# Sparse attention's threshold search: the count of one tile in sixteen on VectorE instead of ScalarE

## The chip, the cores and the metric

One core of a Trainium2 chip runs the whole kernel as one program. Its engines are TensorE (PE), VectorE (DVE), ScalarE (ACT), GpSimd (POOL) and SyncE (SP, which issues the DMAs). The metric is the device time of one execution in microseconds; lower is better.

## The reference

A batch of 8 sequences of 512 tokens with 128 features goes through two transformer layers. Each is a modulated layer norm, an attention, another norm, and a mixture of experts. The change lies in the attention of the second layer, which is sparse: per row of scores the 51 largest are kept, the others become zero (not minus infinity), and the softmax runs over all of them.

```python
scores = jnp.einsum('bhqd,bhkd->bhqk', Q, K) / np.sqrt(d)
k_keep = int(s * (1.0 - SPARSITY))
vals, idx = jax.lax.top_k(scores, k_keep)
sparse = jnp.zeros((n, s), scores.dtype).at[rows, idx.reshape(n, k_keep)].set(vals.reshape(n, k_keep)).reshape(b, H, s, s)
attn = jax.nn.softmax(sparse, axis=-1)
out = jnp.einsum('bhqk,bhkd->bhqd', attn, V)
```

## The kernel before, in words

The kernel runs its phases one after another. The one that matters, `search_attention` (L840), finds for each row the threshold between the 51st and the 52nd score without sorting. A group is four heads of one sequence: 16 tiles of 128 queries by 512 keys. There are 32 groups, and a step `g` is a pipeline over five of them. In step `g`:

- the scores of group `g` are made by PE (`cb`, L1129) and copied to SBUF by VectorE with their row maximum (`copy`, L1224);
- the thresholds of group `g-1` are searched: four rounds, in each of which ScalarE counts, for each of the 16 tiles, how many scores lie above the threshold of their row (L1194: the Sign of score plus `nt`, the negated threshold, summed over the row into `cs`), and POOL moves the threshold by the count (L1057 to L1066). A round has two halves of 8 tiles, and POOL's update of one half runs while ScalarE counts the other;
- group `g-2` is finished: VectorE takes, among the scores below the threshold, the eight largest (`below` and `eight`, L1235 and L1242) and picks the exact one by its rank (L1353 to L1379);
- group `g-3` is computed again, with keys on the partitions: PE makes the masked score `g_p` (L1148), VectorE compares it with zero (`masks`, L1308, output `drop`), PE makes `h_p` from scores and mask (L1157, L1158), ScalarE takes its exponential `w` (L1201), and PE multiplies by the values (`values`, L1114 and L1117);
- the output of group `g-4` is normalised by VectorE (`finish`).

Each step has 16 slots, numbered 0 to 15, and every engine has its own hand-written order over them; semaphores tie the orders together. In slot `s` ScalarE issues four signs, numbers `4s` to `4s+3` of the 64 of a step, and then one exponential, that of mask `s-2`. VectorE handles `FINALS[s]` tiles (one or two in slots 1 to 12, none in 13, 14, 15 and 0), each with `below`, `eight` and `copy`, and then one mask. Behind slot 12 it runs the selection chain, then the mask of slot 13, `finish`, the masks of slots 14 and 15, and a copy of the turned statistics (L1388). There is one buffer each for `g_p` and `h_p`, so PE makes the next `g_p` only after the mask of the last one.

At the end of a step POOL, after the 64th count, runs a closing chain on all 16 tiles (L1081 to L1089): the error of the count, the rounded count, and `fail`, which marks rows whose count is too far off. PE, in slot 0 of the next step, sums these flags over the partitions (L1135); VectorE reads the sums (L1333, L1334), computes `largest` (L1340), loads the flag into a register and branches (L1346). Without a failed row it takes a short path; with one it takes a long path that repeats the selection for the tile. The branch stands ahead of the first `below`.

Of the kernel before, what the change touches and what calls it, by code (L numbers as in the profile page):

```python
# [7 lines left out]
ALU = mybir.AluOpType  # L8
# [831 lines left out]
def search_attention(nc, m, a):  # L840
# [13 lines left out]
    with ExitStack() as c:  # L854
# [20 lines left out]
        low = sb("low", [P, 2, TILES])  # L875
        junk = sb("junk", [P, 2, S], BF16)
        one = sb("one", [P, 1])
        flags = sb("flags", [1, 1 + TILES], mybir.dt.int32)
# [26 lines left out]
        (s_load, s_init, s_ld0, s_ld1, s_vld0, s_vld1, s_kl0, s_kl1, s_st0, s_st1, s_cu, s_cf0, s_cf1, s_cnt, s_big, s_nt, s_po, s_cfin, s_du, s_df0, s_df1, s_flag, s_fin, s_top,  # L905
         s_sel, s_sp, s_fl, s_hp, s_gp, s_exp, s_mk, s_pv, s_u, s_f, s_tok, s_pass, s_pass2, s_pass3, s_split2) = map(sem, (
             "load", "init", "ld0", "ld1", "vld0", "vld1", "kl0", "kl1", "st0", "st1", "cu", "cf0", "cf1", "cnt", "big", "nt", "po", "cfin", "du", "df0", "df1", "flag", "fin", "top",
             "sel", "sp", "fl", "hp", "gp", "exp", "mk", "pv", "u", "f", "tok", "pass", "pass2", "pass3", "split"))

# [71 lines left out]
        with nc.Block() as blk:  # L981
# [48 lines left out]
            def _(pool):  # L1030
                pool.memset(one[:, :], 1.0).then_inc(s_init, 1)
                def emit(g, r, batch):
                    n = [0]
                    base = 37 * (g - 1) + 1
                    par = (r - 1) % 2
# [12 lines left out]
                    for s in range(SLOTS):  # L1048
                        if counts(g) and s and s % 2 == 0 and s // 2 - 1 < 2 * (ROUNDS - 1):
# [3 lines left out]
                            at = slice(8 * group, 8 * group + 8)  # L1053
                            wait(pool, s_cnt, 64 * (g - 1) + 8 * (block + 1))
                            wait(pool, s_po, base + n[0])
                            pool.sem_inc(s_pass, 1)
                            did(pool.tensor_scalar(err[:, at], cs[:, par, rnd, at], 0.5, S / 2 - AIM, ALU.mult, ALU.add))  # L1057
                            wait_own()
# [16 lines left out]
                    if counts(g):  # L1075

                        wait(pool, s_cnt, 64 * g)
                        wait(pool, s_po, base + n[0])
                        wait(pool, s_nt, 7 * (g - 1) + 7)
                        pool.sem_inc(s_pass, 1)  # L1080
                        did(pool.tensor_scalar(err[:, :], cs[:, par, ROUNDS - 1, :], 0.5, S / 2 - AIM, ALU.mult, ALU.add))  # L1081
                        did(pool.tensor_scalar(low[:, par, :], nt[:, par, :], 0.0, None, ALU.is_ge))
                        did(pool.tensor_scalar(count[:, par, :], cs[:, par, ROUNDS - 1, :], 0.5, S / 2 + 0.25, ALU.mult, ALU.add))
                        did(pool.tensor_scalar(ext[:, par, :, 0], nt[:, par, :], -1.0, None, ALU.mult))
                        wait_own()
                        did(pool.tensor_tensor(sq[:, :], err[:, :], err[:, :], ALU.mult))
                        did(pool.tensor_scalar(count[:, par, :], count[:, par, :], ROUNDER, -ROUNDER, ALU.add, ALU.add))
                        wait_own()
                        did(pool.tensor_scalar(fail[:, par, :], sq[:, :], 12.96, None, ALU.is_gt), s_cfin)  # L1089
                        if g_last(g):  # L1090
                            n[0] += 1
                        assert n[0] == 37, n[0]

# [86 lines left out]
            def _(act):  # L1180
                def emit(g, r, batch):
                    for s in range(SLOTS):
                        if counts(g):
                            for n in range(4 * s, 4 * s + 4):
                                rnd, group = n // 16, n // 8 % 2
                                col = 8 * group + n % 8
                                p, at = (r - 1) % 2, 64 * (g - 1) + n
                                if n % 8 == 0:
                                    wait(act, s_nt, 7 * (g - 1) + 1 + (2 * (rnd - 1) + group + 1 if rnd else 0))
                                if n in (0, 8):  # L1190
                                    for k in range(2):
                                        wait(act, s_cf[k], TILES // 2 * (g - 1) + 4 * (group + 1))
                                wait(act, s_cnt, at - 1)
                                act.activation(junk[:, n % 2, :], score[:, p, col, :], ACT.Sign, bias=nt[:, p, col:col + 1],  # L1194
                                               accum_out=cs[:, p, rnd, col:col + 1]).then_inc(s_cnt, 1)
# [15 lines left out]
            def _(dve):  # L1211
# [15 lines left out]
                def middle(g, r, batch, general):  # L1227
# [44 lines left out]
                    for s in range(1, 13):  # L1272
# [21 lines left out]
                        if s == SUMS_AT and ends(g):  # L1294
                            sums(g)
                        masks(g, s)
                    if not general:
                        eight(TILES - 1)
                        dve.sem_inc(s_top, TOPS * TILES)

                def masks(g, s):
                    back, k = unit(s)
# [7 lines left out]
                def emit(g, r, batch):  # L1310
                    q = r % 2
                    masks(g, 0)
                    if not finals(g):
                        tile = 0
                        for s in range(1, 13):
                            for _ in range(FINALS[s] if scores(g) else 0):
                                copy(g, q, tile)
                                tile += 1
                            if s == SUMS_AT and ends(g):
                                sums(g)  # L1320
                            masks(g, s)
                    if finals(g):
# [56 lines left out]
                        dve.tensor_tensor(pt[2], sr, pt[1], ALU.subtract).then_inc(s_sp, 1)  # L1379
                    masks(g, 13)  # L1380
                    if ends(g):
                        finish(g, r, batch)
                    masks(g, 14)
                    masks(g, 15)
                    if finals(g):
# [743 lines left out]
```

## Time and profile before

| what | value |
|---|---|
| median of 3 runs | 3855.84 us (3852.09 to 3858.14) |
| profiled execution, its own time | 3852.68 us |
| its span, first to last instruction | 3850.9 us |
| busy over the span | PE 2834.1, DVE 2482.8, ACT 2441.5, POOL 418.3 us |
| signs of the search on ScalarE (L1194) | 2048, in 1097.5 to 2948.2 us |
| reads of their accumulators | 2048 |
| flag readings (L1340), one a step | 32, in 1146.5 to 2953.1 us |

The span is the profile's; the execution's own time is 1.8 us longer. Busy time counts instructions of an engine that ran; two instructions that follow each other overlap by a few hundredths to tenths of a microsecond, so that the distance of their starts is shorter than their duration. "issue" as a releaser means that the engine waited for nothing that the profile shows, as in a branch. A step is found in the trace by its `largest` (L1340).

### The profile page before, as it was taken

How to read it: one execution, taken by the hardware profiler on the slowest of the kernel's cores; microseconds unless marked ns; L12 is line 12 of the kernel's file. 1: busy time of each engine (PE TensorE's matmuls, PEld its weight loads, DVE VectorE, ACT ScalarE, POOL GpSimd, SP SyncE). 2: the span in 40 equal slices, each digit the busy share in tenths (PEclk: the TensorE clock that was granted, in tenths of full speed). 3: DMA queues.
4: the chain of work that ended last, by engine and by line, in shares of the span. 5: the costliest groups of instructions: out<-in, count | busy, mean ns of one | idle time of the engine just before them, and what ended most of it. 6: DMA issues, size and time to landing. Idle time of an engine off the chain costs nothing. (4 is left out here: it accounts for less than half of the span.)

```text
span 3850.9 us, 64395 instructions
## 1 busy us (share of the span) xinstructions
PE 2834.1 (74%) x16047; PEld 1143.5 (30%) x16047; DVE 2482.8 (64%) x5487; ACT 2441.5 (63%) x5574; POOL 418.3 (11%) x1498
## 2 busy tenths in 40 slices
PE   6888887997725777777757677675676755988877
PEld 4665665775500111111111111111111231222234
DVE  3455553334527877877868778777787435677755
ACT  2444333332369999999969999997896232566630
POOL 0000000001012222221212222211121010000000
PEclk8888888998655555555555555555555666899998
DMA  1000000001730010010000100100000043111100
GB/s 54 2 2 2 2 2 23 1 0 31 240 89 20 26 31 24 22 31 26 19 23 24 31 26 19 31 26 20 26 16 22 2 148 111 42 48 47 44 12 22
DMA packets 132815, 133.35 MB, mean 35 GB/s; under 512 B 16872, under 2 KB 115464, under 8 KB 132432
## 3 DMA queue, kind: packets, MB, share of 16 engines
q1 hardware_dynamic: 132432, 129.49, 11.6%
q14 instruction: 296, 2.42, 0.2%
q8 instruction: 87, 1.43, 0.2%
HBM read 73.73 MB, written 54.53 MB: 33 GB/s over the span
## 5 line engine op out<-in xcount | busy, mean ns | idle before, releaser
L1194 ACT ACTIVATE se_junk<-se_score,se_nt 128x512 bf16<-128x512 f32 x2048 | 1450.8, 719 | 50.2 <-DVE se_score L1224 37.8
L1148 PE MATMUL se_g_p<-se_stack_q,se_stack_k 54*128 54x512 bf16 x512 | 296.9, 580 | 374.9 <-DVE se_drop L1308 373.3
L1308 DVE TENSOR_SCALAR se_drop<-se_g_p 128x512 bf16<-128x512 f32 x512 | 351.3, 686 | 172.0 <-PE se_g_p L1148 164.5
L1235 DVE SCALAR_TENSOR_TENSOR se_work<-se_score,se_ext 128x512 f32<-128x512 f32 x512 | 381.0, 744 | 116.2 <-issue 113.5
L1201 ACT ACTIVATE se_w<-se_h_p 128x512 f32<-128x512 f32 x512 | 303.5, 593 | 215.7 <-PE se_h_p L1158 215.2
L1618 DVE TENSOR_REDUCE dn_stat<-dn_s_p 128x1 f32<-128x512 f32 x512 | 324.1, 684 | 132.2 <-PE dn_s_p L1560 129.1
L1194 ACT ACTIVATION_READ_ACCUMULATOR se_junk<-se_score,se_nt 128x1 f32 x2048 | 408.7, 200 | 0.0
L1224 DVE TENSOR_SCALAR_CACHE_REDUCE se_score<-se_cb 128x512 f32<-128x512 f32 x512 | 345.2, 677 | 94.3 <-PE se_cb L1129 65.8
L1242 DVE MAX8 se_ext<-se_work 128x8 f32<-128x512 f32 x512 | 351.8, 687 | 4.7
L1598 ACT ACTIVATE dn_e<-dn_h_p 128x1024 f32<-128x1024 f32 x256 | 252.3, 1023 | 146.9 <-PE dn_h_p L1551 143.4
L1129 PE MATMUL se_cb<-se_score_k,se_score_q 48*128 48x512 bf16 x512 | 278.4, 587 | 82.3 <-DVE se_score L1224 49.9
L1157 PE MATMUL se_h_p<-se_drop,se_neg_i 128*128 128x512 bf16 x512 | 297.2, 580 | 44.5 <-ACT se_w L1201 43.7
L1158 PE MATMUL se_h_p<-se_stack_q,se_stack_k 54*128 54x512 bf16 x512 | 294.3, 575 | 0.0
L1560 PE MATMUL dn_s_p<-dn_stack_k,dn_stack_q 48*128 48x512 bf16 x512 | 194.6, 416 | 95.5 <-DVE dn_stat L1618 57.4
L1114 PE MATMUL se_u_p<-se_w,se_vq 128*32 128x512 f32 x1024 | 246.6, 1057 | 0.7 <-ACT se_w L1201 0.7
L1148 PEld LDWEIGHTS se_g_p<-se_stack_q,se_stack_k 54*128 54x128 bf16 x512 | 52.4, 102 | 645.1 <-DVE se_drop L1308 585.2
L1880 ACT ACTIVATE ge_act<-ge_up_p 128x1024 f32<-128x1024 f32 x64 | 65.5, 1024 | 147.6 <-PE ge_up_p L1836 147.5
L1057 POOL TENSOR_SCALAR se_err<-se_cs 128x8 f32<-128x8 f32 x192 | 48.6, 253 | 995.3 <-ACT se_junk L1194 995.3
L1539 PE MATMUL dn_u_p<-dn_e,dn_vq 128*32 128x512 f32 x1024 | 145.0, 640 | 7.1 <-ACT dn_e L1598 7.1
L1978 DVE SCALAR_TENSOR_TENSOR ge_acc<-ge_out_p,ge_share,ge_acc 128x128 f32<-128x128 f32 x224 | 64.7, 343 | 117.0 <-PE ge_out_p L1849 117.0
L1157 PEld LDWEIGHTS se_h_p<-se_drop,se_neg_i 128*128 128x128 bf16 x512 | 53.0, 104 | 286.9 <-issue 161.6
L515 DVE TENSOR_TENSOR wa_sc<-wa_sp,wa_qrstd 128x384 f32<-128x384 f32 x64 | 32.7, 553 | 156.0 <-PE wa_sp L402 156.0
(304 smaller groups left out, 4251.8 us busy)
## 6 DMA issues: line engine op xcount, KB each, us to landing
parts<-ps_part SPq DMA_DIRECT2D x144, 128.0 KB, 2.3
se_stack_k<-parts SPq DMA_DIRECT2D x128, 96.0 KB, 2.7
parts<-pd_part SPq DMA_DIRECT2D x96, 128.0 KB, 2.4
v_store<-ps_v SPq DMA_DIRECT2D x8, 1024.0 KB, 4.5
se_vq<-v_store SPq DMA_DIRECT2D x32, 256.0 KB, 2.7
v_store<-pd_v SPq DMA_DIRECT2D x8, 1024.0 KB, 4.9
dn_vq<-v_store SPq DMA_DIRECT2D x32, 256.0 KB, 2.6
se_score_q<-parts SPq DMA_DIRECT2D x64, 96.0 KB, 2.3
```

Source lines behind the costliest of these rows:

```text
L1129: pe.matmul(cb[:, tile % 2, :], score_q[rows_of(i), r % 2, i // 2, t * P:(t + 1) * P], score_k[rows_of(i), r % 2, i // 2, :], start=True, ...
L1148: pe.matmul(g_p[:, :], stack_k[rows_of(i, STAT), q, SIDE_MASK, i // 2, at], stack_q[rows_of(i, STAT), q, i // 2, :], start=True, stop=True ...
L1157: pe.matmul(h_p[:, :], neg_i[:, :], drop[:, ch % 2, i, :], start=True, stop=False)
L1158: pe.matmul(h_p[:, :], stack_k[rows_of(i, STAT), q, SIDE_EXP, i // 2, at], stack_q[rows_of(i, STAT), q, i // 2, :], start=False, stop=True ...
L1194: act.activation(junk[:, n % 2, :], score[:, p, col, :], ACT.Sign, bias=nt[:, p, col:col + 1], accum_out=cs[:, p, rnd, col:col + 1]).then_ ...
L1201: act.activation(w[:, ch % 2, i, :], h_p[:, :], ACT.Exp).then_inc(s_exp, 1)
L1224: dve.tensor_scalar(score[:, p, j, :], cb[:, j % 2, :], 1.0, LOW, ALU.mult, ALU.max, accum_out=rmax[:, p, j:j + 1]).then_inc(s_cf[j % 2], 1)
L1235: dve.scalar_tensor_tensor(work[:, j % 2, :], score[:, q, j, :], ext[:, q, j, 0:1], score[:, q, j, :], ALU.is_lt, ALU.mult).then_inc(s_fin, 1)
L1242: dve.max(ext[:, q, j, 1:9], work[:, j % 2, :]).then_inc(s_fin, 1)
L1308: dve.tensor_scalar(drop[:, ch % 2, i, :], g_p[:, :], 0.0, None, ALU.is_lt).then_inc(s_mk, 1)
L1598: act.activation(e[:, ch % 2, 2 * p:2 * p + 2, :], h_p[:, s % 2, :, :], ACT.Exp).then_inc(s_exp, 1)
L1618: dve.tensor_reduce(stat[:, r % 2, t, i:i + 1], s_p[:, n % 2, :], AX.X, ALU.max, negate=True).then_inc(s_max[n % 2], 1)
```

## The change

In each round the count of tile 15, the last of the sixteen, moves from ScalarE to VectorE. ScalarE leaves it out (60 signs a step instead of 64). VectorE, in slots 3, 7, 11 and 15 and ahead of the slot's mask, turns the sign of the threshold column (`level`, one element per partition), waits for that operation's own end, and compares the tile's 512 scores with it, summing the result into the same place of `cs`. Its sum is a count, where ScalarE's is a sum of signs, so POOL converts tile 15's column by an operation of its own: one more in each update of a round's second half and two more in the closing chain. POOL waits for a second semaphore, `s_dcnt`, at these places. Line numbers from here on are those of the changed kernel where rows of it are shown: L1317 is `level`, L1320 the count, L1328 the mask, L1235 the copy, L1246 `below`, L1253 `eight`.

```diff
+        level = sb("level", [P, 1])
+        junk_d = sb("junk_d", [P, S], BF16)
...
+         s_sel, s_sp, s_fl, s_hp, s_gp, s_exp, s_mk, s_pv, s_u, s_f, s_tok, s_pass, s_pass2, s_pass3, s_split2, s_level, s_dcnt) = map(sem, (
...
-                            wait(pool, s_cnt, 64 * (g - 1) + 8 * (block + 1))
+                            wait(pool, s_cnt, 60 * (g - 1) + 8 * (block + 1) - (block + 1) // 2)
+                            wait(pool, s_dcnt, 4 * (g - 1) + (rnd + 1 if group else 0))
...
-                            did(pool.tensor_scalar(err[:, at], cs[:, par, rnd, at], 0.5, S / 2 - AIM, ALU.mult, ALU.add))
+                            signs = slice(8 * group, 8 * group + 8 - group)
+                            did(pool.tensor_scalar(err[:, signs], cs[:, par, rnd, signs], 0.5, S / 2 - AIM, ALU.mult, ALU.add))
+                            if group:
+                                did(pool.tensor_scalar(err[:, 15:16], cs[:, par, rnd, 15:16], 1.0, -AIM, ALU.mult, ALU.add))
...
-                        wait(pool, s_cnt, 64 * g)
+                        wait(pool, s_cnt, 60 * g)
+                        wait(pool, s_dcnt, 4 * g)
...
-                        did(pool.tensor_scalar(err[:, :], cs[:, par, ROUNDS - 1, :], 0.5, S / 2 - AIM, ALU.mult, ALU.add))
+                        did(pool.tensor_scalar(err[:, 0:15], cs[:, par, ROUNDS - 1, 0:15], 0.5, S / 2 - AIM, ALU.mult, ALU.add))
+                        did(pool.tensor_scalar(err[:, 15:16], cs[:, par, ROUNDS - 1, 15:16], 1.0, -AIM, ALU.mult, ALU.add))
                         did(pool.tensor_scalar(low[:, par, :], nt[:, par, :], 0.0, None, ALU.is_ge))
-                        did(pool.tensor_scalar(count[:, par, :], cs[:, par, ROUNDS - 1, :], 0.5, S / 2 + 0.25, ALU.mult, ALU.add))
+                        did(pool.tensor_scalar(count[:, par, 0:15], cs[:, par, ROUNDS - 1, 0:15], 0.5, S / 2 + 0.25, ALU.mult, ALU.add))
+                        did(pool.tensor_scalar(count[:, par, 15:16], cs[:, par, ROUNDS - 1, 15:16], 1.0, 0.25, ALU.mult, ALU.add))
...
-                                p, at = (r - 1) % 2, 64 * (g - 1) + n
+                                p, at = (r - 1) % 2, 60 * (g - 1) + n - n // 16
+                                if col == 15:
+                                    continue
...
-                        masks(g, s)
+                        masks(g, s, r)
...
-                def masks(g, s):
+                def masks(g, s, r):
+                    if counts(g) and s % 4 == 3:
+                        rnd, p = s // 4, (r - 1) % 2
+                        wait(dve, s_nt, 7 * (g - 1) + 1 + 2 * rnd)
+                        wait(dve, s_dcnt, 4 * (g - 1) + rnd)
+                        dve.tensor_scalar(level[:, :], nt[:, p, 15:16], -1.0, None, ALU.mult).then_inc(s_level, 1)
+                        wait(dve, s_level, 4 * (g - 1) + rnd + 1)
+                        wait(dve, s_cf[1], TILES // 2 * g)
+                        dve.tensor_scalar(junk_d[:, :], score[:, p, 15, :], level[:, 0:1], 0.0, ALU.is_ge, ALU.add,
+                                          accum_out=cs[:, p, rnd, 15:16]).then_inc(s_dcnt, 1)
```

The call `masks(g, s, r)` replaces `masks(g, s)` in all six places, in the short and the long path alike.

VectorE in slot 11, inside the loop over the sequences, before (`se_drop` is the mask):

```order
L1235 SCALAR_TENSOR_TENSOR se_work<-se_score,se_ext 128x512
L1242 MAX se_ext<-se_work 128x8
L278 REGISTER_ALU x2
L1224 TENSOR_SCALAR se_score,se_rmax<-se_cb 128x512
L278 REGISTER_ALU
L1308 TENSOR_SCALAR se_drop<-se_g_p 128x512
L278 REGISTER_ALU
```

and now:

```order
L1246 SCALAR_TENSOR_TENSOR se_work<-se_score,se_ext 128x512
L1253 MAX se_ext<-se_work 128x8
L278 REGISTER_ALU x2
L1235 TENSOR_SCALAR se_score,se_rmax<-se_cb 128x512
L278 REGISTER_ALU
L1317 TENSOR_SCALAR se_level<-se_nt 128x1
L278 REGISTER_ALU
L1320 TENSOR_SCALAR se_junk_d,se_cs<-se_score,se_level 128x512
L278 REGISTER_ALU
L1328 TENSOR_SCALAR se_drop<-se_g_p 128x512
L278 REGISTER_ALU
```

The negation and the count stand between the slot's copy and its mask. Slots 3 and 7 read alike.

VectorE in slots 14 and 15, in the same loop, before (`attn` is the last operation of `finish`, `se_statT` the copy of the statistics):

```order
L1429 TENSOR_TENSOR attn<-se_tot,se_zr 128x4x32
L278 REGISTER_ALU
L1308 TENSOR_SCALAR se_drop<-se_g_p 128x512
L278 REGISTER_ALU
L1308 TENSOR_SCALAR se_drop<-se_g_p 128x512
L278 REGISTER_ALU
L278 ISA
L1388 COPY se_statT<-se_db 24x512
```

and now:

```order
L1449 TENSOR_TENSOR attn<-se_tot,se_zr 128x4x32
L278 REGISTER_ALU
L1328 TENSOR_SCALAR se_drop<-se_g_p 128x512
L278 ISA x2
L1317 TENSOR_SCALAR se_level<-se_nt 128x1
L278 REGISTER_ALU x2
L1320 TENSOR_SCALAR se_junk_d,se_cs<-se_score,se_level 128x512
L278 REGISTER_ALU
L1328 TENSOR_SCALAR se_drop<-se_g_p 128x512
L278 REGISTER_ALU
L278 ISA
L1408 COPY se_statT<-se_db 24x512
```

The fourth count stands between the masks of slots 14 and 15.

POOL's closing chain, in the same loop, before (`se_err` is the error of the count, `se_fail` the flag):

```order
L1081 TENSOR_SCALAR se_err<-se_cs 128x16
L1082 TENSOR_SCALAR se_low<-se_nt 128x16
L1083 TENSOR_SCALAR se_count<-se_cs 128x16
L1084 TENSOR_SCALAR se_ext<-se_nt 128x16
L278 REGISTER_ALU
L1086 TENSOR_TENSOR se_sq<-se_err 128x16
L1087 TENSOR_SCALAR se_count<-se_count 128x16
L278 REGISTER_ALU
L1089 TENSOR_SCALAR se_fail<-se_sq 128x16
```

and now:

```order
L1088 TENSOR_SCALAR se_err<-se_cs 128x15
L1089 TENSOR_SCALAR se_err<-se_cs 128x1
L1090 TENSOR_SCALAR se_low<-se_nt 128x16
L1091 TENSOR_SCALAR se_count<-se_cs 128x15
L1092 TENSOR_SCALAR se_count<-se_cs 128x1
L1093 TENSOR_SCALAR se_ext<-se_nt 128x16
L278 REGISTER_ALU
L1095 TENSOR_TENSOR se_sq<-se_err 128x16
L1096 TENSOR_SCALAR se_count<-se_count 128x16
L278 REGISTER_ALU
L1098 TENSOR_SCALAR se_fail<-se_sq 128x16
```

Two operations on a single column have been added ahead of `fail`.

## Rows read from the trace of the kernel before

**Rows 1.** The page's first part: busy us, share of the span, instructions of each engine

```profile
PE 2834.1 (74%) x16047; PEld 1143.5 (30%) x16047; DVE 2482.8 (64%) x5487; ACT 2441.5 (63%) x5574; POOL 418.3 (11%) x1498
```

**Rows 2.** One line's view, L1340: count, ns min/median/max, first and last start us

```profile
L1340 DVE TENSOR_TENSOR se_largest<-se_rmax,mean x32: 174/176/177, 1146.5 to 2953.1; 128x16 f32<-128x16 f32 x32
```

**Rows 3.** Busy time by stretch: PE, PEld, DVE, ACT, POOL, granted clock, DMA share, GB/s

```profile
1097.00:1146.50 49.50, 14.79 (x29) 2.59 (x29) 16.38 (x52) 48.59 (x137) 9.36 (x45) 0.50 0.15 37
1146.50:1191.30 44.80, 10.31 (x25) 2.03 (x24) 33.17 (x78) 44.77 (x127) 12.50 (x45) 0.50 0.03 10
2187.30:2244.50 57.20, 41.70 (x132) 9.13 (x128) 46.18 (x103) 54.44 (x150) 12.33 (x45) 0.56 0.09 27
2643.60:2727.90 84.30, 43.07 (x132) 9.23 (x128) 58.65 (x124) 55.34 (x150) 11.06 (x45) 0.52 0.07 18
2898.20:2953.10 54.90, 34.03 (x113) 7.26 (x112) 37.43 (x71) 50.41 (x137) 11.62 (x43) 0.59 0.07 19
```

**Rows 4.** VectorE's waits, 2191.3 to 2234.1 us: us in total, times, longest

```profile
DVE se_score L1224 <- PE se_cb L1129: 1.0, 1, 1.0
DVE se_score L1224 <- DVE se_work L1235: 0.3, 1, 0.3
```

**Rows 5.** Timeline of VectorE: start us, us, what [idle before <-releaser]

```profile
2191.38 0.75 DVE L1235 SCALAR_TENSOR_TENSOR se_work<-se_score,se_ext 128x512 f32<-128x512 f32 x1 [3.93 <-issue]
...
2212.12 0.67 DVE L1224 TENSOR_SCALAR_CACHE_REDUCE se_score<-se_cb 128x512 f32<-128x512 f32 x1
...
2212.72 0.68 DVE L1308 TENSOR_SCALAR se_drop<-se_g_p 128x512 bf16<-128x512 f32 x1
...
2234.05 0.69 DVE L1308 TENSOR_SCALAR se_drop<-se_g_p 128x512 bf16<-128x512 f32 x1
...
2237.25 0.69 DVE L1308 TENSOR_SCALAR se_drop<-se_g_p 128x512 bf16<-128x512 f32 x1 [0.19 <-DVE attn L1429]
2238.64 0.69 DVE L1308 TENSOR_SCALAR se_drop<-se_g_p 128x512 bf16<-128x512 f32 x1 [0.70 <-PE se_g_p L1148]
...
2248.27 0.75 DVE L1235 SCALAR_TENSOR_TENSOR se_work<-se_score,se_ext 128x512 f32<-128x512 f32 x1 [3.59 <-issue]
```

**Rows 6.** Timeline of ScalarE in the same step

```profile
2199.96 0.60 ACT L1201 ACTIVATE se_w<-se_h_p 128x512 f32<-128x512 f32 x1 [1.00 <-PE se_h_p L1158]
...
2236.34 0.20 ACT L1194 ACTIVATION_READ_ACCUMULATOR se_junk<-se_score,se_nt 128x1 f32 x1
2236.60 0.60 ACT L1201 ACTIVATE se_w<-se_h_p 128x512 f32<-128x512 f32 x1
2237.09 0.71 ACT L1194 ACTIVATE se_junk<-se_score,se_nt 128x512 bf16<-128x512 f32 x1
...
2239.20 0.71 ACT L1194 ACTIVATE se_junk<-se_score,se_nt 128x512 bf16<-128x512 f32 x1
2239.82 0.19 ACT L1194 ACTIVATION_READ_ACCUMULATOR se_junk<-se_score,se_nt 128x1 f32 x1
2239.91 0.58 ACT L1201 ACTIVATE se_w<-se_h_p 128x512 f32<-128x512 f32 x1
```

**Rows 7.** Timeline of POOL, the closing chain of the same step

```profile
2240.23 0.21 POOL L1081 TENSOR_SCALAR se_err<-se_cs 128x16 f32<-128x16 f32 x1 [5.18 <-ACT se_junk L1194]
2240.51 0.25 POOL L1082 TENSOR_SCALAR se_low<-se_nt 128x16 f32<-128x16 f32 x1
...
2242.02 0.26 POOL L1089 TENSOR_SCALAR se_fail<-se_sq 128x16 f32<-128x16 f32 x1 [0.19 <-POOL se_count L1087]
```

**Rows 8.** Timeline of VectorE in the projection, and the view of line L779

```profile
937.95 0.15 DVE L776 TENSOR_SCALAR ps_kbar<-ps_ksum 128x1 f32<-128x1 f32 x1 [14.96 <-ACT ps_qkc L740]
938.14 0.91 DVE L779 TENSOR_SCALAR ps_qkc<-ps_qkc,ps_kbar 128x512 f32<-128x512 f32 x1
...
L779 DVE TENSOR_SCALAR ps_qkc<-ps_qkc,ps_kbar x8: 486/486/925, 938.1 to 1046.6; 128x512 f32<-128x512 f32 x8
```

**Rows 9.** The page's costliest groups: busy us, mean ns of one, idle before

```profile
L1224 DVE TENSOR_SCALAR_CACHE_REDUCE se_score<-se_cb 128x512 f32<-128x512 f32 x512 | 345.2, 677 | 94.3 <-PE se_cb L1129 65.8
```

More of the change, by code:

```diff
@@ L905, in search_attention @@
         (s_load, s_init, s_ld0, s_ld1, s_vld0, s_vld1, s_kl0, s_kl1, s_st0, s_st1, s_cu, s_cf0, s_cf1, s_cnt, s_big, s_nt, s_po, s_cfin, s_du, s_df0, s_df1, s_flag, s_fin, s_top,
-         s_sel, s_sp, s_fl, s_hp, s_gp, s_exp, s_mk, s_pv, s_u, s_f, s_tok, s_pass, s_pass2, s_pass3, s_split2) = map(sem, (
+         s_sel, s_sp, s_fl, s_hp, s_gp, s_exp, s_mk, s_pv, s_u, s_f, s_tok, s_pass, s_pass2, s_pass3, s_split2, s_level, s_dcnt) = map(sem, (
              "load", "init", "ld0", "ld1", "vld0", "vld1", "kl0", "kl1", "st0", "st1", "cu", "cf0", "cf1", "cnt", "big", "nt", "po", "cfin", "du", "df0", "df1", "flag", "fin", "top",
-             "sel", "sp", "fl", "hp", "gp", "exp", "mk", "pv", "u", "f", "tok", "pass", "pass2", "pass3", "split"))
+             "sel", "sp", "fl", "hp", "gp", "exp", "mk", "pv", "u", "f", "tok", "pass", "pass2", "pass3", "split", "level", "dcnt"))
         s_ld, s_kl, s_vld, s_st = (s_ld0, s_ld1), (s_kl0, s_kl1), (s_vld0, s_vld1), (s_st0, s_st1)
@@ L1033, in emit @@
                     n = [0]
-                    base = 37 * (g - 1) + 1
+                    base = 42 * (g - 1) + 1
                     par = (r - 1) % 2
@@ L1091, in emit @@
                             n[0] += 1
-                        assert n[0] == 37, n[0]
+                        assert n[0] == 42, n[0]
                 g_last = lambda g: isinstance(g, int) and g == N
@@ L1193, in emit @@
                                 wait(act, s_cnt, at - 1)
-                                act.activation(junk[:, n % 2, :], score[:, p, col, :], ACT.Sign, bias=nt[:, p, col:col + 1],
+                                act.activation(junk[:, (n - n // 16) % 2, :], score[:, p, col, :], ACT.Sign, bias=nt[:, p, col:col + 1],
                                                accum_out=cs[:, p, rnd, col:col + 1]).then_inc(s_cnt, 1)
@@ L1311, in emit @@
                     q = r % 2
-                    masks(g, 0)
+                    masks(g, 0, r)
                     if not finals(g):
@@ L1320, in emit @@
                                 sums(g)
-                            masks(g, s)
+                            masks(g, s, r)
                     if finals(g):
@@ L1379, in emit @@
                         dve.tensor_tensor(pt[2], sr, pt[1], ALU.subtract).then_inc(s_sp, 1)
-                    masks(g, 13)
+                    masks(g, 13, r)
                     if ends(g):
                         finish(g, r, batch)
-                    masks(g, 14)
-                    masks(g, 15)
+                    masks(g, 14, r)
+                    masks(g, 15, r)
                     if finals(g):
```

## The prediction

> **What bounds the kernel now.** I read the page's busy shares first: ScalarE and VectorE are each busy some 64% of the whole span, and neither stands out [rows 1]. So the sparse search has to be looked at by itself. The flag reading of VectorE (`largest`, L1340) runs once per step, 32 times between 1146.5 and 2953.1 us [rows 2]. The 31 distances between them are, by the table of stretches [rows 3], one of 44.8 us at the start, one of 54.9 us at the end, two of 84.3 us (steps in which a tile failed and VectorE took the long branch), and so 27 ordinary ones of (1806.6 - 44.8 - 54.9 - 2 x 84.3) / 27 = 57.0 us. In an ordinary step ScalarE is busy 54.4 of 57.2 us and VectorE 46.2. Read as shares, this says that ScalarE is the bound and VectorE has 11 us to spare. That reading has to be checked against the waits, because a step is a loop through both engines.
>
> The loop, in the step that begins at 2191.38 us, goes like this [rows 4 to 7]. I call M the start of the first `below` (L1235), after VectorE has read the flags and branched. From M to the mask of slot 13 VectorE works for 42.67 us and waits only 1.3 us of it: 1.0 us once for a score matmul and 0.3 us for itself [rows 4, 5]. The mask of slot 13 starts at 2234.05. The exponential of slot 14, which needs that mask by way of three matmuls, starts 2.55 us later, at 2236.60 [rows 5, 6]. ScalarE had read its accumulator from 2236.34 and would have been ready at 2236.43, since an exponential elsewhere follows that read's start by 0.09 us (2239.82 and 2239.91 [rows 6]). So the two engines reach slot 14 within 0.17 us of each other: **both are bounds**, and ScalarE's last visible wait in the step, 1.0 us at 2199.96, lies in slot 3. Then come the four signs of slot 15; the last accumulator is read by 2240.01. POOL's closing chain runs from 2240.23 to 2242.28 [rows 7], and M of the next step is 2248.27, 5.99 us after it: flag matmul, last mask, flags, and 3.59 us in which VectorE reads the flag and branches. 2191.38 to 2248.27 is 56.89 us, an ordinary step.
>
> VectorE's idle time is therefore real but in the wrong place. It lies between slot 14 and the next M, most of it behind POOL's closing chain, and no count can be put there: counts 3, 7 and 11 stand ahead of slot 13.
>
> **What the change does to each engine.** ScalarE loses 4 of 64 signs in a step. One costs 0.70 us from start to start (three of them from 2237.09 to 2239.20 [rows 6]). The one in slot 3 was followed by a wait of 1.0 us, those in slots 7 and 11 would give 1.4 us if ScalarE alone set the pace, and the one in slot 15 gives 0.70 us behind the exponential of slot 14.
>
> VectorE gains in slots 3, 7, 11 and 15 a negation of one column (`level`), a wait for that negation's own end, and a compare with a sum over 512 columns, all of it ahead of the slot's mask. The price of one:
> - `level`, 128x1: the like operation L776 takes 0.15 us [rows 8].
> - The gap until the dependent operation starts: 0.04 us between L776 and L779 [rows 8], 0.3 us between `below` and the copy that waits for it [rows 4]. I take 0.10, nearer to the first, as that pair too is a small scalar and the wide operation that reads it.
> - The count itself. No row has a summed compare with its source in SBUF. The nearest from above is `below` (L1235), two SBUF reads, 0.75 us [rows 5]; the nearest from below is L779, a plain scalar operation on 128x512 fp32 in SBUF, median 0.49 us [rows 8]. Between them stands the score copy L1224, a scalar operation with an accumulator, 677 ns [rows 9], and the following mask starts 0.60 us after it, at the same time as the accumulator's read [rows 5]. I take its 0.60 us, because it is the same kind of instruction with the same kind of accumulator. As the 0.68 us copy holds its follower for 0.60, the ends are 0.67 and 0.41 us.
>
> Together 0.85 us for one count (0.60 to 1.12 with all ends). By the Trainium skill ("VectorE: DVE Perf Modes", section "The perf-mode tier table") a tensor_scalar on fp32 data in SBUF reaches the 2x mode. The 486 ns of L779 agree; by that rule the count would hold its follower for 0.41 us, and the sum would be the smaller one given below as a rival.
>
> Three counts lie between M and the mask of slot 13: 3 x 0.85 = **2.55 us later**. The fourth falls into the 0.70 us in which VectorE waits for `g_p` ahead of the mask of slot 15 [rows 5], so it costs that mask nearly nothing; but its end is now waited for by POOL. From the mask of slot 14 (2237.25) it is 0.60 + 0.25 + 0.76 us with the read, 2238.9, plus 2.55: 2241.4. ScalarE's last sign: 2236.60 + 2.55 for the exponential, then the same tail less one sign, 3.41 - 0.70 = 2.71 us: 2241.86. ScalarE still ends last, 1.85 us later than the 2240.01 of before. So the step's end moves by 2.55 - 0.70 = +1.85 us: ScalarE's savings in slots 7 and 11 become waits for `h_p`.
>
> POOL's closing chain gains two operations on one column (L1081 and L1083 are split). Its like operations start 0.28 us apart or less (2240.23 to 2240.51 [rows 7]); I take 0.2 each, **+0.40 us** (0.3 to 0.6). Nothing covers it: PE's flag matmul and with it M wait for `fail`. The extra operation in POOL's update of the second half-round is free: the round's thresholds are needed two slots later. The wait of `level` for these thresholds is free for the same reason; behind it on VectorE's queue are the mask and all that follows, so if it did bind, it would cost in full. PE and the DMA queues issue what they issued.
>
> **The sum**, per step 2.55 - 0.70 + 0.40 = +2.25 us. In the two 84.3 us steps ScalarE waits long for VectorE anyway, busy 55 us of 84 [rows 3], so the same +2.25 us applies there. 29 x 2.25 = +65.2 us. Three steps are ScalarE's alone, with VectorE busy 16.4 of 49.5, 33.2 of 44.8 and 37.4 of 54.9 us [rows 3]: the first two give 4 x 0.70 - 0.40 = 2.4 us each, the last 3 x 0.70 - 0.40 = 1.7 us, together -6.5 us. Sum +58.7 us. The profiled execution took 3852.68 us: 3911.4 us. It lies 3.2 us under the median of the three runs, by which it would be 3914.5. I forecast **3912 us**, slower by 1.5%.
>
> **The rivals.**
> - *ScalarE alone is the bound (faster).* For it: 54.4 of 57.2 us busy, and from slot 4 on not one wait of its own that the waits show. If VectorE could take its counts in slack, a step would end 3 x 0.70 - 0.40 = 1.7 us earlier, 29 x 1.7 + 6.5 = 56 us in all: 3797 us. It decides if VectorE has at least 2.5 us of idle time between M and slot 13. The waits show 1.3.
> - *A cheap count.* 0.15 + 0.10 + 0.41 = 0.66 us: a step gains 1.98 - 0.70 + 0.40 = 1.68 us, 29 x 1.68 - 6.5 = +42 us: 3895 us.
> - *The 1.0 us wait for the score matmul takes up one count.* I let it move along with VectorE, since PE's work of these slots starts on a mask. If it vanishes: +1.25 us a step, +30 us: 3882 us.
> - *A dear count.* 0.15 + 0.30 + 0.67 = 1.12 us and 0.6 us at POOL: 3.36 - 0.70 + 0.60 = 3.26 us a step, +88 us: 3941 us.
> - *Nothing moves.* It needs a step within 0.5 us of before, that is a count that holds VectorE for 0.3 us or less, under every end above, or half of the first rival.
>
> **How the numbers follow.** 0.2%, 7.7 us, is about what a measurement of this kernel can tell from no change. Chances: my forecast 0.58 (3897 to 3928 us); cheap count 0.12; wait taken up 0.07; dear count 0.11; ScalarE alone, 0.07; nothing moves, 0.05. All but the last two are slower. The range from 3880 to 3938 us takes in everything but the last two and about half of the dear count: some 0.18 is left out. Faster 0.07, same 0.05, slower 0.88.
>
> **What would show it.** Right: ordinary steps of about 59.2 us by the distances of `largest`; the first mask after the selection chain (slot 13) some 45.2 us after M; ScalarE with new waits for `h_p` in slots 4 to 14 that add up to about 2 us, and busy less; VectorE with hardly any wait between M and slot 13; a count of about 0.68 us and a `level` of 0.15; POOL's closing chain of some 2.5 us. Wrong: steps shorter than 57.0 us, a ScalarE still busy without waits from slot 4 to slot 15, or a VectorE that waits for `nt` ahead of a `level`. If the branch to M (3.6 to 4 us) changed its length with the longer code, the sum would be off by 32 times that.

## The result and the profile after

The changed kernel takes 3927.3 us (median of 4 runs, 3915.76 to 3933.97), the kernel before 3853.97 us (median of 4, 3841.39 to 3858.14). The ratio is 1.0193, with a 95% interval of 1.0158 to 1.0227: slower by 74 us by the ratio (73 by the medians), where 3912 us had been forecast in a range of 3880 to 3938. The profiled execution took 3915.76 us (span 3913.7) and is the shortest of the four, so sums over its trace come out 11.5 us below the median.

The page's first part, as in [rows 1]:

```profile
PE 2813.1 (72%) x15975; PEld 1151.1 (29%) x16047; DVE 2584.1 (66%) x5871; ACT 2366.4 (60%) x5318; POOL 460.1 (12%) x1658
```

VectorE has 101 us more and ScalarE 75 us less. VectorE's 128 counts were busy for 95.5 us and its 128 negations for 19.0, by two lines of the view that groups instructions by line (busy us, mean ns of one, then idle before); each count overlaps a little with what follows it, so less than their sum is added:

```profile
L1320 DVE TENSOR_SCALAR_CACHE_REDUCE se_junk_d<-se_score,se_level 128x512 bf16<-128x512 f32 x128 | 95.5, 746 | 10.7
L1317 DVE TENSOR_SCALAR se_level<-se_nt 128x1 f32<-128x1 f32 x128 | 19.0, 148 | 14.4 <-POOL se_nt L1072 14.4
```

All 14.4 us in which `level` waited for `nt` fall ahead of the first flag reading, in two waits; in the steps behind it VectorE does not wait for a threshold. The flag reading is L1360 now; its view, as in [rows 2]:

```profile
L1360 DVE TENSOR_TENSOR se_largest<-se_rmax,mean x32: 174/176/177, 1138.6 to 3015.1; 128x16 f32<-128x16 f32 x32
```

The first and the last are 1876.5 us apart, 69.9 us more than the 1806.6 before. This search also began 5.3 us earlier in this execution (first sign at 1092.2 instead of 1097.5 us), in phases that the change doesn't touch. Four stretches, as in [rows 3]; the first is from the first sign to the first flag reading, the others are the second step, an ordinary one and the last:

```profile
1092.20:1138.60 46.40, 14.38 (x28) 2.59 (x29) 19.34 (x62) 45.95 (x131) 10.34 (x50) 0.50 0.17 39
1138.60:1183.50 44.90, 10.28 (x25) 1.99 (x23) 36.34 (x90) 42.37 (x118) 13.28 (x50) 0.50 0.01 1
2222.00:2281.50 59.50, 40.03 (x129) 9.02 (x128) 49.22 (x114) 51.95 (x142) 12.95 (x50) 0.56 0.09 24
2962.90:3015.10 52.20, 32.85 (x112) 7.31 (x112) 40.11 (x83) 47.59 (x129) 13.13 (x48) 0.63 0.07 20
```

Read against [rows 3]: from its first sign the first step is shorter by 2.7 us, the last is by 2.6, the second is not shorter (44.9, was 44.8), and the ordinary step has grown. Over the 27 ordinary steps the mean distance is 59.44 us (56.98 before), in the two long ones 87.2 (84.3). The 27 ordinary steps have grown by 66.6 us together and the two long ones by 5.9: 66.6 + 5.9 - 2.7 + 0.1 - 2.6 = 67.3 us, which is what the first sign and the last flag reading have moved apart (1855.6 to 1922.9 us). The granted clock in the ordinary step is 0.56 in both traces.

VectorE in the ordinary step from M at 2225.95, as in [rows 5]:

```profile
2225.95 0.75 DVE L1246 SCALAR_TENSOR_TENSOR se_work<-se_score,se_ext 128x512 f32<-128x512 f32 x1 [3.95 <-issue]
...
2248.25 0.15 DVE L1317 TENSOR_SCALAR se_level<-se_nt 128x1 f32<-128x1 f32 x1
2248.44 0.75 DVE L1320 TENSOR_SCALAR_CACHE_REDUCE se_junk_d<-se_score,se_level 128x512 bf16<-128x512 f32 x1
2249.11 0.08 DVE L1320 DVE_READ_ACCUMULATOR se_junk_d<-se_score,se_level 128x1 f32 x1
2249.11 0.69 DVE L1328 TENSOR_SCALAR se_drop<-se_g_p 128x512 bf16<-128x512 f32 x1
...
2271.31 0.69 DVE L1328 TENSOR_SCALAR se_drop<-se_g_p 128x512 bf16<-128x512 f32 x1
...
2274.51 0.69 DVE L1328 TENSOR_SCALAR se_drop<-se_g_p 128x512 bf16<-128x512 f32 x1 [0.19 <-DVE attn L1449]
2275.11 0.14 DVE L1317 TENSOR_SCALAR se_level<-se_nt 128x1 f32<-128x1 f32 x1
2275.40 0.75 DVE L1320 TENSOR_SCALAR_CACHE_REDUCE se_junk_d<-se_score,se_level 128x512 bf16<-128x512 f32 x1
2276.07 0.08 DVE L1320 DVE_READ_ACCUMULATOR se_junk_d<-se_score,se_level 128x1 f32 x1
2276.07 0.69 DVE L1328 TENSOR_SCALAR se_drop<-se_g_p 128x512 bf16<-128x512 f32 x1
...
2285.41 0.75 DVE L1246 SCALAR_TENSOR_TENSOR se_work<-se_score,se_ext 128x512 f32<-128x512 f32 x1 [3.64 <-issue]
```

The count of slot 7 runs 746 ns and its mask starts 0.67 us after it. From the start of `level` to the start of the mask are 0.86 us; in slot 15 they are 0.96, as the count starts 0.29 us behind `level` instead of 0.19. The mask of slot 13, at 2271.31, stands at M + 45.36 (42.67 before). The mask of slot 15 follows its count with no idle time: the fourth count has filled the 0.70 us wait of [rows 5] and moved this mask by 0.17 us against that of slot 14. The branch still takes 3.6 to 4.2 us in the ordinary steps. VectorE's waits from M to the mask of slot 13, as in [rows 4]:

```profile
DVE se_score L1235 <- PE se_cb L1138: 1.0, 1, 1.0
DVE se_score L1235 <- DVE se_work L1246: 0.3, 1, 0.3
```

They are those of before: the 1.0 us for the score matmul was neither taken up nor made longer. ScalarE's waits for `h_p` between M and the next M are 7.4 us in 8 pieces (in the step before the change they were 3.0 us in 4):

```profile
ACT se_w L1212 <- PE se_h_p L1167: 7.4, 8, 1.9
```

POOL's closing chain of this step, as in [rows 7]:

```profile
2276.92 0.23 POOL L1088 TENSOR_SCALAR se_err<-se_cs 128x15 f32<-128x15 f32 x1 [4.62 <-ACT se_junk L1205]
2277.22 0.19 POOL L1089 TENSOR_SCALAR se_err<-se_cs 128x1 f32<-128x1 f32 x1
...
2279.18 0.26 POOL L1098 TENSOR_SCALAR se_fail<-se_sq 128x16 f32<-128x16 f32 x1 [0.19 <-POOL se_count L1096]
```

It is released by ScalarE's last sign, not by the fourth count, and takes 2.52 us (2.05 before).

### The profile page after: what moved, and what is told of

It reads as the page before. It is cut to its first block and busy times, and to the rows that moved or that the text cites. A ratio compares the mean times of both kernels' runs of the same rounds, so it can differ in the third digit from the quotient of the medians.

```text
span 3913.7 us, 65160 instructions
## 1 busy us (share of the span) xinstructions
PE 2813.1 (72%) x15975; PEld 1151.1 (29%) x16047; DVE 2584.1 (66%) x5871; ACT 2366.4 (60%) x5318; POOL 460.1 (12%) x1658
## 3 DMA queue, kind: packets, MB, share of 16 engines
q1 hardware_dynamic: 132432, 129.49, 11.5%
## 5 line engine op out<-in xcount | busy, mean ns | idle before, releaser
L1205 ACT ACTIVATE se_junk<-se_score,se_nt 128x512 bf16<-128x512 f32 x1920 | 1356.6, 711 | 54.2 <-DVE se_score L1235 37.7
L1246 DVE SCALAR_TENSOR_TENSOR se_work<-se_score,se_ext 128x512 f32<-128x512 f32 x512 | 381.7, 746 | 116.6 <-issue 114.0
L1328 DVE TENSOR_SCALAR se_drop<-se_g_p 128x512 bf16<-128x512 f32 x512 | 351.6, 687 | 134.5 <-PE se_g_p L1157 128.8
L1235 DVE TENSOR_SCALAR_CACHE_REDUCE se_score<-se_cb 128x512 f32<-128x512 f32 x512 | 346.1, 678 | 95.1 <-PE se_cb L1138 69.0
L1205 ACT ACTIVATION_READ_ACCUMULATOR se_junk<-se_score,se_nt 128x1 f32 x1920 | 367.9, 192 | 0.0
L1253 DVE MAX8 se_ext<-se_work 128x8 f32<-128x512 f32 x512 | 352.8, 689 | 4.7 <-DVE se_work L1246 0.9
L1157 PEld LDWEIGHTS se_g_p<-se_stack_q,se_stack_k 54*128 54x128 bf16 x512 | 52.5, 103 | 739.4 <-DVE se_drop L1328 679.2
L1166 PE MATMUL se_h_p<-se_drop,se_neg_i 128*128 128x512 bf16 x440 | 258.0, 586 | 9.6 <-ACT se_w L1212 9.5
L1869 PEld LDWEIGHTS ge_out_p<-ge_w,ge_act 128*128 128x128 f32 x1024 | 123.1, 192 | 26.8 <-issue 21.8
```

Of the source, the lines that this page charges most:

```text
L1157: pe.matmul(g_p[:, :], stack_k[rows_of(i, STAT), q, SIDE_MASK, i // 2, at], stack_q[rows_of(i, STAT), q, i // 2, :], start=True, stop=True ...
L1166: pe.matmul(h_p[:, :], neg_i[:, :], drop[:, ch % 2, i, :], start=True, stop=False)
L1205: act.activation(junk[:, (n - n // 16) % 2, :], score[:, p, col, :], ACT.Sign, bias=nt[:, p, col:col + 1], accum_out=cs[:, p, rnd, col:col ...
L1235: dve.tensor_scalar(score[:, p, j, :], cb[:, j % 2, :], 1.0, LOW, ALU.mult, ALU.max, accum_out=rmax[:, p, j:j + 1]).then_inc(s_cf[j % 2], 1)
L1246: dve.scalar_tensor_tensor(work[:, j % 2, :], score[:, q, j, :], ext[:, q, j, 0:1], score[:, q, j, :], ALU.is_lt, ALU.mult).then_inc(s_fin, 1)
L1253: dve.max(ext[:, q, j, 1:9], work[:, j % 2, :]).then_inc(s_fin, 1)
```

## The experiments

**Theory.** In an ordinary step VectorE and ScalarE meet at slot 14. What the change puts ahead of the mask of slot 13 on VectorE is paid in full, what it takes from ScalarE ahead of that point becomes waits for `h_p`, and only the last count and POOL's chain act on the end of the step. **Rivals:** ScalarE's signs set the step; the cost lies in the number of counts and not in their place; the order inside a slot doesn't matter; it is the source in SBUF, not the sum, that makes the count dear.

All runs together, with medians over the 27 ordinary steps of each trace (us; the times from M are to the start of the mask of slot 13, to the end of the last sign with the reading of its sum, and to the end of `fail`):

| kernel | median us | ratio to before, 95% | step | mask 13 | last sign | `fail` |
|---|---|---|---|---|---|---|
| before | 3853.97 | 1 | 57.0 | 42.5 | 48.6 | 50.9 |
| after | 3927.3 | 1.0193 (1.0158 to 1.0227) | 59.5 | 45.3 | 50.5 | 53.4 |
| e1, signs out | 3825.71 | 0.9930 (0.9905 to 0.9955) | 56.4 | 42.5 | 47.8 | 50.0 |
| e2, counts added | 3933.09 | 1.0228 (1.0196 to 1.0259) | 59.5 | 45.3 | 51.2 | 53.5 |
| e3, POOL's chain alone | 3864.17 | 1.0032 (1.0017 to 1.0046) | 57.4 | 42.6 | 48.6 | 51.4 |
| e4, last round alone | 3856.7 | 1.0019 (0.9995 to 1.0043) | 56.9 | 42.6 | 47.9 | 50.6 |
| e5, no sum | 3900.66 | 1.0119 (1.0100 to 1.0137) | 58.6 | 44.3 | 49.6 | 52.5 |
| e7, counts behind the mask | 3898.26 | 1.0117 (1.0098 to 1.0136) | 58.6 | 44.4 | 49.7 | 52.6 |
| e6, counts beside the branch | 3803.1 | 0.9889 (0.9858 to 0.9920) | 54.9 | 42.6 | 45.3 | 47.6 |

From the end of `fail` to the next M, where no kernel but e6 changes the work, the traces differ by themselves: 6.02 to 6.37 us by the medians. Steps of two traces can therefore be compared to some 0.2 us only; the times from M are firmer.

**e1, the signs taken away and nothing in their place.** The kernel before, less the four signs of tile 15; nobody counts that tile:

```diff
+                pool.memset(cs[:, :, :, 15:16], 2 * AIM - S).then_inc(s_seed, 1)
...
+                                if col == 15:
+                                    continue
```

> The kernel before, in which ScalarE leaves out the four signs of tile 15 and nobody counts in their place (tile 15 gets a fixed count, so its threshold is not searched and its output is not the reference's); nothing is added to any engine. Theory (VectorE's work from M to the mask of slot 13 sets the exponential of slot 14, so that only the sign of slot 15 shows): ordinary steps 0.7 us shorter, 56.3 us; mask of slot 13 still 42.5 us after M; 29 x 0.7 + 3 x 2.8 = about 29 us less in all, ratio 0.9925. Rival (ScalarE alone is the bound): 2.1 us a step and 2.8 in the three others, 69 us less, ratio 0.982.

Measured 0.9930: a step loses 0.66 us on average, about one sign's worth, though ScalarE does 2.8 us less (to the end of `fail` it is 0.81 us; the way from there to M was longer in this trace). Two lines of VectorE's timeline, M and the mask of slot 13:

```profile
2124.49 0.75 DVE L1239 SCALAR_TENSOR_TENSOR se_work<-se_score,se_ext 128x512 f32<-128x512 f32 x1 [3.94 <-issue]
...
2166.99 0.69 DVE L1312 TENSOR_SCALAR se_drop<-se_g_p 128x512 bf16<-128x512 f32 x1
```

The mask still comes at M + 42.5. So three of the four signs are worth nothing in an ordinary step, even with VectorE's work left as it was: the saving that the change could have had at best was 27 us.

**e2, the counts added and nothing taken away.** The kernel before with `level` and the count in slots 3, 7, 11 and 15, written to a column that nobody reads; all 64 signs and POOL as before. `level` is made from another column (`sd`) by the same kind of operation:

```diff
+                        dve.tensor_scalar(level[:, :], sd[:, p, 15:16], Z0, None, ALU.mult).then_inc(s_level, 1)
...
+                        dve.tensor_scalar(junk_d[:, :], score[:, p, 15, :], level[:, 0:1], 0.0, ALU.is_ge, ALU.add,
+                                          accum_out=spare[:, rnd:rnd + 1]).then_inc(s_dcnt, 1)
```

> The kernel before with VectorE's negation, wait and summed compare added in slots 3, 7, 11 and 15, their sum going to a spare column that nobody reads; ScalarE still takes all 64 signs and POOL is as before. Theory: the mask of slot 13 comes 2.7 us later, as in the changed kernel, and the whole step with it: ordinary steps 59.7 us, 29 x 2.7 = 78 us more, ratio 1.020. Rival (ScalarE alone is the bound, VectorE has slack): steps stay at 57.0 us, ratio 1.000. Rival (the changed kernel lost its time at POOL's new wait, not on VectorE): ratio 1.000 too.

Measured 1.0228; steps 2.53 us longer on average. M and the mask of slot 13, in one of them:

```profile
2180.32 0.75 DVE L1238 SCALAR_TENSOR_TENSOR se_work<-se_score,se_ext 128x512 f32<-128x512 f32 x1 [3.84 <-issue]
...
2225.59 0.69 DVE L1320 TENSOR_SCALAR se_drop<-se_g_p 128x512 bf16<-128x512 f32 x1
```

The mask comes at M + 45.27 here and at M + 45.28 by the median, as in the changed kernel. VectorE's part alone is as large as the whole change. Counts that no engine waits for cost as much as counts that POOL needs, so it is VectorE's time ahead of the mask of slot 13 that costs, not a wait for the counts.

**e3, POOL's closing chain alone.** The kernel before with L1081 and L1083 split into 15 columns and one:

```diff
-                        did(pool.tensor_scalar(err[:, :], cs[:, par, ROUNDS - 1, :], 0.5, S / 2 - AIM, ALU.mult, ALU.add))
+                        did(pool.tensor_scalar(err[:, 0:15], cs[:, par, ROUNDS - 1, 0:15], 0.5, S / 2 - AIM, ALU.mult, ALU.add))
+                        did(pool.tensor_scalar(err[:, 15:16], cs[:, par, ROUNDS - 1, 15:16], 0.5, S / 2 - AIM, ALU.mult, ALU.add))
```

> The kernel before with POOL's two operations of the closing chain split into 15 columns and one column, as in the change, with the same constants; all 64 signs on ScalarE, nothing on VectorE. Theory (nothing covers the closing chain): the chain from its first operation to the end of fail grows from 2.06 to 2.5 us, steps by 0.45 us, 32 x 0.45 = 14 us more, ratio 1.0037. Rival (PE's work of slot 15 covers it): steps stay at 57.0 us, ratio 1.000.

Measured 1.0032; steps 0.51 us longer on average. The chain, first and last instruction:

```profile
2134.87 0.23 POOL L1081 TENSOR_SCALAR se_err<-se_cs 128x15 f32<-128x15 f32 x1 [4.97 <-ACT se_junk L1196]
...
2137.13 0.26 POOL L1091 TENSOR_SCALAR se_fail<-se_sq 128x16 f32<-128x16 f32 x1 [0.19 <-POOL se_count L1089]
```

2.52 us instead of 2.05: nothing hides it. The three parts add up, within the 0.2 us: -0.66 (e1) + 2.53 (e2) + 0.51 (e3) = +2.38 us a step, of the measured +2.46.

**e4, the move in the last round alone.** The changed kernel with one count (slot 15) on VectorE and 63 signs on ScalarE:

```diff
-                    if counts(g) and s % 4 == 3:
+                    if counts(g) and s == 15:
...
-                                if col == 15:
+                                if n == 63:
                                     continue
```

> The changed kernel with the move made in the last round alone: one count (slot 15) on VectorE, 63 signs on ScalarE, the split operations of POOL in the closing chain only. Theory (only counts that stand between M and the mask of slot 13 lengthen the step): the mask of slot 13 stays at M + 42.5 us; the last sign comes 0.7 us earlier, POOL's chain is 0.5 to 0.6 us longer, so a step is 56.9 to 57.0 us, ratio to the kernel before 0.998 to 1.000. Rival (every count costs a quarter of the measured +2.5 us, wherever it stands): +0.63 us a step, 57.6 us, ratio 1.005.

Measured 1.0019, between the two expected values: the interval takes in the upper end of the theory's 0.998 to 1.000 and excludes the rival's 1.005 only just. The steps tell more: the mask of slot 13 stays at M + 42.6, the last sign ends 0.7 us earlier, and the median step is 56.9 us. The mean is 57.11, since every fourth step, where the loop over the sequences turns, VectorE stands 0.8 us longer ahead of the mask of slot 1, with issue as the releaser, and the step before it has a wait ahead of M that is some 0.6 us longer. What makes it stand there is open; it is no wait for a count. The fourth count by itself is free; with POOL's longer chain it just loses what the one sign gives.

**e5, the compare without its sum.** The changed kernel; tile 15's counts are set once:

```diff
+                pool.memset(cs[:, :, :, 15:16], AIM).then_inc(s_seed, 1)
...
-                        dve.tensor_scalar(junk_d[:, :], score[:, p, 15, :], level[:, 0:1], 0.0, ALU.is_ge, ALU.add,
-                                          accum_out=cs[:, p, rnd, 15:16]).then_inc(s_dcnt, 1)
+                        dve.tensor_scalar(junk_d[:, :], score[:, p, 15, :], level[:, 0:1], 0.0, ALU.is_ge, ALU.add).then_inc(s_dcnt, 1)
```

> The changed kernel with VectorE's compare not summing (cs of tile 15 is set once to its aim, so this tile's threshold is not searched and its output is not the reference's). Theory, after the Trainium skill (VectorE: DVE Perf Modes, the perf-mode tier table) and the 486 ns of L779: the sum is what makes the count slow, and the plain compare runs about 490 ns and holds its follower about 0.41 us instead of 0.67; three of them give back 0.78 us, the mask of slot 13 comes at M + 44.5 us, steps are 58.7 us, ratio to the kernel before about 1.013. Rival (it is the source in SBUF or the threshold as a column, not the sum): still about 746 ns, mask of slot 13 at M + 45.25, steps 59.5 us, ratio 1.019.

Measured 1.0119. The view of the line:

```profile
L1322 DVE TENSOR_SCALAR se_junk_d<-se_score,se_level x128: 485/486/489, 1113.6 to 2994.5; 128x512 bf16<-128x512 f32 x128
```

486 ns, the same as the plain operation of [rows 8], against 746 ns with the sum; the mask of slot 13 comes 0.94 us earlier than in the changed kernel by the medians and 0.86 by the means, where 3 x 0.26 = 0.78 us were expected. The three stretches between masks that hold a count are shorter by 0.29, 0.27 and 0.27 us. So the sum is what makes the count dear, and not the source or the column. The 2x mode that the Trainium skill ("VectorE: DVE Perf Modes", section "The perf-mode tier table") states for a tensor_scalar on fp32 data in SBUF agrees with the plain compare's 486 ns. The summed one is 260 ns slower on the same data.

**e7, the counts behind the mask.** The changed kernel with the counts of slots 3, 7 and 11 behind their slot's mask; slot 15's stays ahead:

```diff
+                def masks(g, s, r):
+                    if s == 15:
+                        tally(g, s, r)
+                    mask(g, s)
+                    if s != 15:
+                        tally(g, s, r)
```

> The changed kernel with the counts of slots 3, 7 and 11 behind the slot's mask instead of ahead of it (slot 15's stays ahead). Theory (in the changed kernel the 1.0 us wait for the score matmul in slot 9 moved along because PE's work for it starts on a mask that the count ahead of it delays): with the mask of slot 7 ahead of the count, PE starts 0.9 us earlier against VectorE and the wait shrinks from 1.0 us to 0 to 0.2; the mask of slot 13 comes at M + 44.3 us, steps are 58.6 us, ratio to the kernel before about 1.012. Rival (only the sum of VectorE's work counts, or the wait moves elsewhere): mask of slot 13 at M + 45.25, steps 59.5 us, ratio 1.019.

Measured 1.0117, steps 58.48 us on average instead of 59.44. VectorE's waits from one M to the mask of slot 13:

```profile
DVE se_work L1246 <- issue: 3.8, 1, 3.8
DVE se_score L1235 <- DVE se_work L1246: 0.3, 1, 0.3
```

The wait for `cb` is gone: PE starts on the mask of slot 7 while VectorE counts. In this step the mask of slot 13 comes at M + 44.33 instead of 45.36. The count is the same and does as much work; some 29 us of the change's 74 were its place in the slot.

**e6, the counts where VectorE is idle.** A count of the first round needs nothing from the step it stands in, as its thresholds are set in the step before. So this is the kernel before with the first round's counts of tiles 12 to 15 on VectorE, issued behind `largest` and ahead of the reading of the flag and the branch; the 60 remaining signs stand in slots 0 to 14:

```diff
+                        early(g, r)
                         any_flag = dve.value_load(
...
+                        for i in range(4):
+                            dve.tensor_scalar(junk_d[:, i, :], score[:, p, 12 + i, :], level[:, i:i + 1], 0.0, ALU.is_ge, ALU.add,
+                                              accum_out=cs[:, p, 0, 12 + i:13 + i]).then_inc(s_dcnt, 1)
```

> Another version: VectorE takes four counts of the first round alone (tiles 12 to 15) and issues them just ahead of the flag's load and branch, where its trace shows 3.6 to 4 us of idle time in every step; the negation of the four columns stands ahead of the mask of slot 0. ScalarE's 60 signs fill slots 0 to 14, so that none stands in slot 15. POOL's closing chain is as before. Theory (VectorE's engine works through its queue while the flag is loaded and the branch is taken): M to the mask of slot 13 stays 42.5 us, the last sign ends some 2.8 us earlier, steps are 54.3 us, 29 x 2.7 = 78 us less, ratio 0.980. Rival (the four counts hold up the load and the branch): 4 x 0.67 = 2.7 us are added ahead of M, steps stay near 57.0 us, ratio 1.000.

Measured 0.9889 (0.9858 to 0.9920): faster than both kernels by the medians, by 50 us on the kernel before in the same comparison (3853.27 us; 43 us by the ratio) and by 124 us on the changed one, but this is little more than half of the 78 us that were expected. VectorE around one branch:

```profile
2037.02 0.18 DVE L1365 TENSOR_TENSOR se_largest<-se_rmax,mean 128x16 f32<-128x16 f32 x1 [0.34 <-DVE se_flags L1359]
2037.64 0.75 DVE L1321 TENSOR_SCALAR_CACHE_REDUCE se_junk_d<-se_score,se_level 128x512 bf16<-128x512 f32 x1 [0.44 <-DVE se_largest L1365]
...
2039.64 0.74 DVE L1321 TENSOR_SCALAR_CACHE_REDUCE se_junk_d<-se_score,se_level 128x512 bf16<-128x512 f32 x1
2040.31 0.08 DVE L1321 DVE_READ_ACCUMULATOR se_junk_d<-se_score,se_level 128x1 f32 x1
2041.57 0.75 DVE L1242 SCALAR_TENSOR_TENSOR se_work<-se_score,se_ext 128x512 f32<-128x512 f32 x1 [1.18 <-issue]
```

Four counts run in 2.75 us, and the wait called issue ahead of M falls from 3.59 [rows 5] to 1.18 us. From `largest` to M are 4.55 us instead of 3.76 (medians 4.66 and 3.90): most of the counts' work lies beside the branch. The last sign ends 3.3 us earlier, more than the 2.8 expected, but part is given back: from the end of `fail` to M the median has grown from 6.12 to 7.26 us, of which that is 0.8, and every fourth step takes some 56.7 us instead of 54.8, with a `level` that waits 2.3 us at the turn of the loop over the sequences:

```profile
DVE se_level L1312 <- issue: 2.3, 1, 2.3
```

So a step is 1.78 us shorter on average.

## Why the prediction came out as it did

- **Which engine bounds a step**: as forecast, and shown by e1 and e2. VectorE's time from M to the mask of slot 13 acts in full; ScalarE's share of 54.4 us busy was no evidence for the faster rival. Of the 1.3 us that VectorE waited, the change took up nothing; the order of e7 takes up the 1.0.
- **One count at 0.85 us**: mis-sized. The three stretches between masks that hold a count grew by 0.97, 0.86 and 0.86 us (slots 3, 7 and 11), 2.69 us together or 0.90 for one, where 2.55 stood; the mask of slot 13 moved against M by 2.78 us by the medians and 2.71 by the means. The 0.60 us that I took from the score copy's hold is 0.67, since the summed compare takes 746 ns, as long as `below`; the upper end of the bounds was the right one for the hold. The gap behind `level` is 0.04 us in slots 7 and 11 and 0.14 in slots 3 and 15 (0.10 assumed). So in slots 7 and 11 the forecast's 0.85 us came out by luck: the hold was 0.07 us too short and the gap 0.06 too long. The cheap count fails on the sum, by e5.
- **The 1.0 us wait moves along**: it did, with the same 1.0 us, and e7 shows why: PE's work for it starts behind a mask that the count stands ahead of.
- **The fourth count**: in the wait for `g_p`, as forecast (e4). It ends at M + 50.1, 0.4 us ahead of the last sign.
- **ScalarE at the end of the step**: the last sign moved by +1.95 us, 1.85 forecast.
- **POOL's chain at +0.40**: mis-sized, 0.61 us from the last sign to the end of `fail`. 0.47 are the two operations (e3). The other 0.14 lie ahead of the chain: it starts 0.36 us after the last sign instead of 0.22. In e5 and e7, too, it starts after 0.36, in e2 and e3, where POOL waits for ScalarE's counts alone, after 0.22; but e4 waits for both semaphores and starts after 0.22 by the median. What makes the 0.14 us is open.
- **Three steps of ScalarE's alone, -6.5 us**: missed in the second and too low in the last. The first gave 2.7 us (2.4 forecast), the last 2.6 (1.7), the second nothing. (In the last one all four signs count, where I had taken three: e1 shortens it by 2.8 us.) In the second step VectorE reaches slot 3 late, and the forecast had no term for POOL's wait for its counts in the rounds; that the extra work of POOL's updates is free was said, but not what this wait does to ScalarE. POOL's timeline and ScalarE's, in the second step:

```profile
1151.04 0.56 POOL L1061 TENSOR_SCALAR se_err<-se_cs 128x7 f32<-128x7 f32 x1 [8.09 <-DVE se_junk_d L1320]
```

```profile
1153.86 0.72 ACT L1205 ACTIVATE se_junk<-se_score,se_nt 128x512 bf16<-128x512 f32 x1 [2.51 <-POOL se_nt L1072]
```

  POOL waits 8.09 us for the count of slot 3, and ScalarE then waits 2.51 us for the new threshold, nearly all of the 2.8 us that it had saved. In e1, without any count, the second step is 2.5 us shorter.
- **New waits of ScalarE, "about 2 us" in slots 4 to 14**: they are 3.5 us (0.92, 0.84, 0.92 and 0.85), and one in slot 3 has grown from 1.00 to 1.89. Two engines that had met at slot 14 drift apart by VectorE's gain and by the signs that ScalarE lost ahead of it. These two are 2.55 + 3 x 0.70 = 4.65 us by the forecast's own terms; from slot 3 on 4.4 us were added, so "about 2" was too low even by its own terms.
- **The sum**: +2.46 us an ordinary step for +2.25, and -5.2 for -6.5 us, which is +67 us in the search against +58.7. The profiled executions as a whole are 63 us apart, as this search began 5.3 us earlier. The median of the changed kernel lies 11.5 us above its profiled run; where the other executions spend that, no trace shows. The mis-sized terms alone are 8.6 us of search. That the profiled execution lies within 4.4 us of the forecast's 3911.4 is luck by the earlier start, and so is part of the nearness of the total.
- **The dear count**: the measured time is as near to this rival's 3941 us (14 us) as to the forecast (15 us), and two of its terms came true: the hold of 0.67 us and POOL's 0.6. Its gap of 0.30 us did not, so a count cost 0.90 us and not 1.12, and the step of +2.46 us lies next to the forecast's +2.25 and far from the rival's +3.26.

## What to carry to other kernels

An engine with idle time has room for work only at the place where the idle time lies: measure it between the points at which it meets the other engine, and not over the step. Taking work from one of two engines that arrive together gave only what lay behind the meeting point (e1: 2.8 us of work for 0.66), while work added ahead of that point costs in full (e2, on VectorE: three counts of 0.90 us for 2.5 us a step). If work must move, look for the place first: behind the mask it cost 45 us instead of 74, and beside a flag reading and branch four counts cost 0.8 us and made the step shorter.

## What the runs showed of the hardware beyond what was expected

- A compare of 512 fp32 columns in SBUF with a column's value takes 486 ns, and 746 ns when it sums into an accumulator, whose read is 83 ns more but lies under the next instruction. The score copy with the same accumulator, from PSUM, takes 677 ns [rows 9].
- VectorE works through instructions issued ahead of a flag reading and a branch while these are under way: four counts with 2.75 us of work lengthened the distance from `largest` to M by 0.8 us (e6), while the wait ahead of M that had been 3.59 us was 1.18.
- In the changed kernel a negation of one column and the wide operation that waits for it start 0.19 us apart in slots 7 and 11, and 0.29 in slots 3 and 15 (medians). What tells the slots apart is open.
